# GNN and mixture-of-experts kernel: 28 instead of 20 tiles pass all experts ahead of the choice, their neighbours' column sums move, and stored batches are loaded earlier

## The diff under test

`GROUPS` goes from 5 to 7, so 28 tiles are done in `relations` and 21 are left as tail; `p.rec` holds 28 slots, and the tiles 28 to 48 are loaded into it once its first tenants are normalized, after all 28 stores of `x3b`. The 42 column-sum matmuls of the tail are issued at the end of TensorE's program in `relations`, each pair of tiles when its statistics are ready. `choose_two` also loads gamma, beta and, for the first two done batches, the normalized and the residual rows, and waits for these six transfers. `feed_forward` asks for the two experts' weights first and for b2 behind them; VectorE scales w2 ahead of the first batch and no longer after it. The list of batches becomes done 0, done 1, done 2, tail 0, done 3, tail 1, done 4, done 5, tail 2, done 6, tail 3 to 5.

```diff
@@ -58,7 +58,7 @@
 DBINS, LEAST = 32, 3
 E0, H0 = 32, 64
 E1, H1 = 8, 512
-G, GROUPS = 4, 5
+G, GROUPS = 4, 7
 DONE, TAIL = G * GROUPS, NT - G * GROUPS
 CAPACITY = float(-(-N_NODES * 5 // (4 * E1)))
 NEVER = -3e38
@@ -1325,8 +1325,10 @@
     WIDTH = 2 * WIN - SHARED
     F = H1 // P
     LOCAL = E1 * F
-    FREE = TAIL - DONE
-    assert DONE % 2 == 0 and FREE >= 0
+    FREE = max(TAIL - DONE, 0)
+    REUSED = DONE + FREE
+    X_LOADS = 32 if FREE else 16
+    assert DONE % 2 == 0
     with p.phase() as ctx:
         def sb(n, s, d):
             return ctx.enter_context(nc.sbuf_tensor(n, s, d))
@@ -1364,6 +1366,7 @@
         idx_ready, gathered = ([p.sem(f"rel_{x}{u}") for u in range(2)] for x in ("idx_ready", "gathered"))
         steps_p = p.sem("rel_steps_p")
         x3_done, x3b_ready, tail_ready = p.sem("rel_x3_done"), p.sem("rel_x3b_ready"), p.sem("rel_tail_ready")
+        rows_done, summed_up = p.sem("rel_rows_done"), p.sem("rel_summed_up")
         x3_out = [p.sem(f"rel_x3_out{u}") for u in range(2)]
         t_named, t_ranks = p.sem("rel_t_named"), p.sem("rel_t_ranks")
         t_at, t_window, t_idx, t_rows, t_done, t_steps, t_begin = (
@@ -1401,21 +1404,22 @@
         def _(sp):
             sp.dma_start(b1_rows[:], a["L1_ffn_b1"].rearrange("e (f q) -> (e f) q", q=P)).then_inc(b1_in, 16)
             sp.dma_start(beta[:], bass.AP(tensor=a["L1_ffn_beta"].tensor, offset=0, ap=[[0, P], [1, D]])).then_inc(beta_in, 16)
-            sp.dma_start(p.rec[:, FREE:TAIL, :], moved[:, 0:DONE, :]).then_inc(x_in[0], 16)
-            sp.dma_start(p.rec[:, 0:FREE, :], moved[:, DONE:TAIL, :]).then_inc(x_in[0], 16)
+            sp.dma_start(p.rec[:, FREE:REUSED, :], moved[:, 0:DONE, :]).then_inc(x_in[0], 16)
+            if FREE:
+                sp.dma_start(p.rec[:, 0:FREE, :], moved[:, DONE:REUSED, :]).then_inc(x_in[0], 16)
             for e in range(E1):
                 sp.dma_start(w1[:, e], a["L1_ffn_W1"][e].rearrange("(k q) f -> q k f", q=P)).then_inc(w_in[2 * e // E1], 16)
                 sp.dma_start(w2[:, e * F:(e + 1) * F, :], a["L1_ffn_W2"][e].rearrange("(f q) d -> q f d", q=P)).then_inc(w_in[2 * e // E1], 16)
-            sp.wait_ge(x_in[0], 32)
+            sp.wait_ge(x_in[0], X_LOADS)
             for t in range(DONE):
                 sp.wait_ge(x3b_ready, t + 1)
                 sp.dma_start(moved[:, t, :], x3b[t % 2][:]).then_inc(x3_out[t % 2], 16)
-            for g in range(GROUPS):
+            for g in range(-(-(NT - REUSED) // G)):
+                lo, hi = g * G, min((g + 1) * G, NT - REUSED)
                 sp.wait_ge(xn_ready, g + 1)
-                sp.dma_start(p.rec[:, FREE + g * G:FREE + (g + 1) * G, :],
-                             moved[:, TAIL + g * G:TAIL + (g + 1) * G, :]).then_inc(x_in[1], 16)
+                sp.dma_start(p.rec[:, FREE + lo:FREE + hi, :], moved[:, REUSED + lo:REUSED + hi, :]).then_inc(x_in[1], 16)
                 sp.wait_ge(x_in[1], 16 * (g + 1))
-                sp.sem_inc(tail_ready, G)
+                sp.sem_inc(tail_ready, hi - lo)
 
         @block.gpsimd
         def _(pool):
@@ -1519,6 +1523,13 @@
             with pe.Fori(1, GROUPS - 1) as g:
                 group(g)
             group(GROUPS - 1, True)
+            for t in range(TAIL):
+                pe.wait_ge(rows_done, t // 2 + 1)
+                for k in range(KD):
+                    ins = pe.matmul(p.bank[1 + k][:, 0:1], p.rec[:, t, k * P:(k + 1) * P], p.ms[:, DONE + t, 2:3],
+                                    start=(t == 0), stop=(t == TAIL - 1))
+            ins.then_inc(summed_up, 1)
+            pe.wait_ge(summed_up, 1)
 
         @block.scalar
         def _(act):
@@ -1693,25 +1704,30 @@
                 chain_p.back(PAIR_STEPS)
                 dve.sem_inc(x3_done, 1)
 
-            dve.wait_ge(x_in[0], 32)
+            dve.wait_ge(x_in[0], X_LOADS)
             for u in range(2):
                 dve.sem_inc(x3_out[u], 16)
 
             def pair(i, tail, reused):
                 if reused:
-                    dve.wait_ge(tail_ready, 2 * i + 2 - TAIL)
+                    dve.wait_ge(tail_ready, 2 * i + 2 - REUSED)
                     p.alone(dve)
                 for u in range(2):
                     t = 2 * i + u
                     tile(i, u, t, t - DONE if tail else t + FREE, tail)
                 spread_of(i, 2 * i, 2)
-
-            for lo, hi, tail, reused in ((0, DONE // 2, False, False), (DONE // 2, TAIL // 2, True, False), (TAIL // 2, PAIRS, True, True)):
+                if tail:
+                    dve.sem_inc(rows_done, 1)
+
+            for lo, hi, tail, reused in ((0, DONE // 2, False, False), (DONE // 2, REUSED // 2, True, False), (REUSED // 2, PAIRS, True, True)):
+                if lo == hi:
+                    continue
                 with dve.Fori(lo, hi) as i:
                     pair(i, tail, reused)
-            dve.wait_ge(tail_ready, DONE)
+            dve.wait_ge(tail_ready, NT - REUSED)
             tile(PAIRS, 0, NT - 1, NT - 1 - DONE, True)
             spread_of(PAIRS, NT - 1, 1)
+            dve.sem_inc(rows_done, 1)
             for u in range(2):
                 dve.wait_ge(x3_out[u], 16)
 
@@ -1735,6 +1751,7 @@
         means_ready, w_in, summed, mean_ready, logits_done, steps, exp_ready, exp_done, pair_ready, spread_done = (
             p.sem(f"two_{x}") for x in ("means_ready", "w_in", "summed", "mean_ready", "logits_done", "steps",
                                         "exp_ready", "exp_done", "pair_ready", "spread_done"))
+        ahead = p.sem("two_ahead")
         block = ctx.enter_context(nc.Block())
         logit, e, rw, s, eq, rev, s2, q = (row[:, n, :] for n in range(8))
         pair = one[:, 10:12]
@@ -1743,15 +1760,16 @@
         def _(sp):
             sp.dma_start(wr[:], a["L1_ffn_Wr"].rearrange("(k q) e -> q k e", q=P)).then_inc(w_in, 16)
             sp.dma_start(br[:], a["L1_ffn_br"].rearrange("(o e) -> o e", o=1)).then_inc(w_in, 16)
+            for n, name in enumerate(("L1_ffn_gamma", "L1_ffn_beta")):
+                sp.dma_start(p.gb[:, n], bass.AP(tensor=a[name].tensor, offset=0, ap=[[0, P], [1, D]])).then_inc(ahead, 16)
+            for g in range(2):
+                sp.dma_start(p.xd[g][:], p.xn_table.rearrange("(g j q) d -> g q j d", q=P, j=G)[g]).then_inc(ahead, 16)
+                sp.dma_start(p.x3[g][:], p.x_moved.rearrange("(t q) d -> q t d", q=P)[:, g * G:(g + 1) * G, :]).then_inc(ahead, 16)
+            sp.wait_ge(ahead, 16 * 6)
 
         @block.tensor
         def _(pe):
 
-            for t in range(TAIL):
-                for k in range(KD):
-                    ins = pe.matmul(p.bank[k][:, 0:1], p.rec[:, t, k * P:(k + 1) * P], p.ms[:, DONE + t, 2:3],
-                                    start=(t == 0), stop=(t == TAIL - 1))
-            ins.then_inc(summed, 1)
             pe.wait_ge(means_ready, 1)
             pe.matmul(p.bank[4][:, 0:1], p.ones[:], means[:], start=True, stop=True).then_inc(summed, 1)
             pe.wait_ge(w_in, 32)
@@ -1773,10 +1791,10 @@
             chain = Chain(p, dve, steps)
             dve.tensor_reduce(means[:], p.ms[:, DONE:NT, 3], AX, ALU.add).then_inc(means_ready, 1)
             chain(dve.tensor_reduce(grouped[:], p.sums[:].rearrange("q (g k) -> q k g", k=KD), AX, ALU.add))
-            dve.wait_ge(summed, 2)
+            dve.wait_ge(summed, 1)
             chain(dve.tensor_copy(means[:], p.bank[4][:, 0:1]))
             for k in range(KD):
-                ins = dve.tensor_tensor(sums[:, k:k + 1], p.bank[k][:, 0:1], means[:], ALU.add)
+                ins = dve.tensor_tensor(sums[:, k:k + 1], p.bank[1 + k][:, 0:1], means[:], ALU.add)
             chain(ins)
             chain(dve.tensor_tensor(sums[:], sums[:], grouped[:], ALU.add))
             dve.tensor_scalar(sums[:], sums[:], 1.0 / N_NODES, None, ALU.mult).then_inc(mean_ready, 1)
@@ -1839,6 +1857,7 @@
         while ready and GROUPS - len(ready) < share:
             BATCHES.append(("done", ready.pop(0)))
         BATCHES.append(("tail", n))
+    assert BATCHES[0] == ("done", 0) and BATCHES[1] == ("done", 1)
     with p.phase() as ctx:
         def sb(n, s, d):
             return ctx.enter_context(nc.sbuf_tensor(n, s, d))
@@ -1848,13 +1867,11 @@
         b1_rows = sb("ff_b1_rows", [EF, P], F32)
         b1 = sb("ff_b1", [P, EF], F32)
         b2 = sb("ff_b2", [P, 2, D], F32)
-        gb = sb("ff_gb", [P, 2, D], F32)
+        gb, xd, x3 = p.gb, p.xd, p.x3
         xg = sb("ff_xg", [P, TAIL, D], F32)
         xt = [sb(f"ff_xt{s}", [P, KD, G * P], F32) for s in range(2)]
         gt = [sb(f"ff_gt{s}", [P, EF, G * P], F32) for s in range(2)]
         ye = [[sb(f"ff_ye{s}{n}", [P, G, D], F32) for n in range(2)] for s in range(2)]
-        xd = [sb(f"ff_xd{s}", [P, G, D], F32) for s in range(2)]
-        x3 = [sb(f"ff_x3{s}", [P, G, D], F32) for s in range(2)]
         y = [sb(f"ff_y{s}", [P, G, D], F32) for s in range(2)]
         z = [sb(f"ff_z{s}", [P, G, D], F32) for s in range(2)]
```

(27 more changed lines are left out.)

## What the kernel has to compute

```python
# 6250 nodes, D = 256, 100000 edges, 16 relations
x = x + L1_gnn(layernorm(x))   # transformed[rel_type, src] * norm, summed by dst
x = x + L1_ffn(layernorm(x)[None])

# L1_ffn: batch 1, sequence 6250, F = 512, 8 experts
logits = mean(x, axis=1) @ Wr + br            # one routing decision for all 6250 nodes
rw = softmax(logits); rw = softmax(rw * min(1, capacity / load))
top_w, top_i = top_k(rw, 2); top_w = softmax(top_w)
h = gelu(einsum('nd,edf->enf', xf, W1) + b1)  # exact gelu
y = einsum('enf,efd->end', h, W2) + b2
out = layer_norm(sum over the two chosen experts of top_w * y + x) * gamma + beta
```

## The kernel as it stood

| | us |
|---|---|
| median of 3 runs (lowest to highest) | 3174.28 (3172.42 to 3178.28) |
| profiled execution, own time | 3175.51 |
| its span in the trace | 3173.8 |
| PE busy / DVE busy / ACT busy / POOL busy | 2449.2 / 1760.3 / 850.3 / 1947.8 |
| matmuls of all experts in `relations`, L1492 and L1501, for five groups | 300.6 and 299.8 |
| `rel_rows<-transformed` gathers on POOL, L1437, x799, busy and idle before | 756.0 and 475.3 |

### Profiler output for the unedited kernel

One profiled execution on the slowest core, in us unless ns is written; L12 is line 12 of the kernel. 1 busy time (PEld: TensorE's weight loads), 2 busy tenths in 40 slices (PEclk: granted clock), 3 DMA queues, 4 the chain that ended last, 5 costly groups with the idle time before them and its releaser, 6 DMA issues. The chain is left out here.

```text
span 3173.8 us, 37270 instructions
## 1 busy us (share of the span) xinstructions
PE 2449.2 (77%) x8964; PEld 1576.1 (50%) x8964; DVE 1760.3 (55%) x4135; ACT 850.3 (27%) x1683; POOL 1947.8 (61%) x1900
## 2 busy tenths in 40 slices
PE   4537999999999999999979918999999300004897
PEld 3425566656665666565546505666666200003565
DVE  6776555555556666666640046665555544543664
ACT  2211333333333333333223303333333100002221
POOL 6477555646666777778830057777777777760443
PEclk9767999999999999999989958999999755555999
DMA  7553544445445555555531374555554433332210
GB/s 251 119 172 89 152 136 129 142 148 146 139 143 158 150 148 159 168 159 150 147 98 67 111 257 145 157 152 169 155 156 142 124 105 104 106 98 86 77 56 29
DMA packets 241629, 428.29 MB, mean 135 GB/s; under 512 B 49866, under 2 KB 132418, under 8 KB 241538
## 3 DMA queue, kind: packets, MB, share of 16 engines
q0 software_dynamic: 84608, 232.41, 27.6%
q1 hardware_dynamic: 131250, 171.29, 15.8%
q10 hardware_dynamic: 25680, 23.60, 2.2%
HBM read 271.16 MB, written 155.97 MB: 135 GB/s over the span
## 5 line engine op out<-in xcount | busy, mean ns | idle before, releaser
L810 POOL DMA_INDIRECT gat_rows<-h_table,idx x799 | 901.4, 1128 | 424.5 <-issue 231.3
L1437 POOL DMA_INDIRECT rel_rows<-transformed,rel_idx x799 | 756.0, 946 | 475.3 <-issue 466.5
L1054 PE MATMUL bank<-tr_wr,tr_xt 128*128 128x512 f32 x1568 | 724.0, 600 | 39.1 <-ACT tr_row L903 34.3
L1054 PEld LDWEIGHTS bank<-tr_wr,tr_xt 128*128 128x128 f32 x1568 | 293.4, 191 | 328.9 <-issue 277.6
L1019 PE MATMUL bank<-mo_xt,mo_w 128*128 128x256 f32 (+1 forms) x1600 | 431.8, 393 | 15.2 <-ACT mo_ht L894 13.5
L1626 DVE SCALAR_TENSOR_TENSOR bank<-rel_rows,rel_now,bank 128x256 f32<-128x256 f32 x823 | 403.1, 490 | 40.3
L903 ACT ACTIVATE tr_row<-bank 128x512 f32<-128x512 f32 x392 | 233.8, 597 | 675.8 <-PE bank L1054 662.6
L1037 PE MATMUL bank<-mo_w,mo_ht 128*128 128x256 f32 x1568 | 369.3, 381 | 4.5 <-ACT mo_ht L894 4.5
L1019 PEld LDWEIGHTS bank<-mo_xt,mo_w 128*128 128x128 f32 x1600 | 286.9, 192 | 148.0 <-issue 101.4
L1209 DVE TENSOR_TENSOR gat_rows<-gat_rows 128x1024 f32<-128x1024 f32 (+1 forms) x169 | 254.5, 1529 | 156.2 <-DVEq L1200 156.2
L1037 PEld LDWEIGHTS bank<-mo_w,mo_ht 128*128 128x128 f32 x1568 | 299.1, 191 | 55.5 <-issue 11.0
(11 more groups left out here) (295 smaller groups left out, 2342.2 us busy)
## 6 DMA issues: line engine op xcount, KB each, us to landing
transformed<-tr_row SPq DMA_DIRECT2D x392, 256.0 KB, 2.2
ys<-ex_y ACTq DMA_DIRECT2D x160, 128.0 KB, 2.2
gat_rows<-h_table,idx POOLq DMA_INDIRECT x799
rel_rows<-transformed,rel_idx POOLq DMA_INDIRECT x799
ex_w<-L_ffn_W SPq DMA_DIRECT2D x16, 512.0 KB, 12.2
h_table<-hrow SPq DMA_DIRECT2D x49, 132.0 KB, 2.4
records<-xa SPq DMA_DIRECT2D x49, 132.0 KB
x_moved<-tr_x SPq DMA_DIRECT2D x24, 256.0 KB, 3.2
```

The costliest lines, as they stand in the source:

```text
L810: pool.indirect_dma_start(out=rows[:, column(u, j), :], out_offset=None, in_=p.h_table[:], in_offset=bass.IndirectOffsetOnAxis(ap=idx[u][: ...
L1054: ins = pe.matmul(p.bank[6 + c % 2][:], xt2[:, k, u * P:(u + 1) * P], wr[:, k, m * CW:(m + 1) * CW], start=(k == 0), stop=(k == KD - 1))
L1437: pool.indirect_dma_start(out=rows[:, column(u, j), :], out_offset=None, in_=p.transformed[:], in_offset=bass.IndirectOffsetOnAxis(ap=idx[ ...
```

## Expected

GpSimd's gathers were to pace the relational layer and TensorE the last stage, everything behind that layer lying on the path. Terms -22 - 3 - 5.5 - 59.7 + 2 = -88 us gave 3086 us, range 3076 to 3104.

## Measured

Faster: a run takes 2.7% less time than it did.

| | before | after |
|---|---|---|
| median, us | 3173.35 | 3086.91 |
| lowest to highest of 4 runs, us | 3170.74 to 3178.28 | 3083.65 to 3090.1 |
| span of the profiled execution, us | 3173.8 | 3088.3 |
| ratio to before, 95% interval | | 0.9726, 0.9709 to 0.9743 |

A forecast was written before the change was run, and what follows sets the result against it.

The forecast's parts named there:

- Two more groups are hidden in the relational layer: Relational layer: GpSimd's gathers set the pace, so added matmuls, about 120 us a group, end before the last gather, costing nothing.
- The danger named, slower gathers by denser stores: Gathers behind tile 28: 340 at 0.35 us more each would cost 120 us, ending about 3205 us; chance of slower 0.02.
- Two batches fewer, -59.7 us: Last stage: TensorE, on the chain without a break at 29.9 us a batch, has six tail batches, not eight: -59.7 us.
- The column sums leave the choice: Choice: 24.9 us of matmuls go, about 1 us returns at the layer's end, six transfers cost some 2 us: about -22 us.
- The last stage's start, -3 us: Start of last stage: ScalarE normalizes 21 tiles, not 29, and weights are asked for some 2 us sooner: -3 us.
- The wait for the scaled w2, -5.5 us: Last stage: scaling w2 first removes a wait of 5.5 us: -5.5 us.
- The late reload of tile 28, +2 us: Tile 28's reload starts only after tile 27 is stored, mostly absorbed by VectorE's wait for gathers: +2 us.
- VectorE needs 11 to 15 us for a stored batch and fits between: Last stage: VectorE, at 11 to 15 us a stored batch and about 10 a tail batch, fits between TensorE's batches.
- The rival account: Last stage, from the experiments: VectorE's 13 batches set the pace; five groups would take at most 3107 us; no chance given.

## Looking back

### Why the prediction held, and which of its steps missed

Before the change, TensorE computed the tail tiles of the last stage without a gap from its third batch on, one batch of four in 29.86 us, and VectorE idled 86.2 us there waiting for its results. The cause of the gain is that two of these batches now go through all experts in the relational layer, where TensorE stood idle. With this part alone undone (five groups, all else changed) the kernel took 3143.58 us, 56.7 us more than the changed kernel's 3086.91 us, and its last stage 59.0 us more. The other parts of the change are worth the remaining 29.8 us (3173.35 to 3143.58 us), most of them in the choice. The prediction had 3086 us in a range of 3076 to 3104. Its steps one by one:

- Two more groups are hidden in the relational layer. Right. GpSimd issued 80 gathers in 100 us beside the added matmuls and 81 before without them; from the first gather to VectorE's last statistics it was 1026.65 us before and 1027.69 us after, and 1026.64 us with an eighth group. The danger named, slower gathers by denser stores, did not show, although the DMA engines moved 140 GB/s there in all and not 105.
- Two batches fewer, -59.7 us. Right in mechanism; the stretch from the start of TensorE's third batch to VectorE's last read of a full batch shrank by 57.9 us (168.87 to 110.95). The 1.8 us that lack are mainly TensorE's new wait of 1.6 us for VectorE.
- The column sums leave the choice, a little of them comes back at the end of the relational layer, and the six early transfers cost a wait: -22 us net. Nearly right. The choice fell from 35.46 to 13.25 us, -22.2 us, with a wait of 2.3 us for the transfers, forecast at 2 us. But the net was to hold the hand-over at the end of the layer too, forecast at 1 us, and that cost 1.5 us (1.86 to 3.39 us from the last statistics to the choice), so the net is -20.7 us. With the sums put back the choice took 28.63 us, 15.4 us more, and the kernel 3099.86 us.
- The last stage's start, -3 us. Right, 14.47 to 11.36 us, and both reasons given are needed. With five groups and the weights asked for first it was again 14.47 us, with a wait of 3.3 us for ScalarE, which had 29 tiles to normalize: asking earlier is worth nothing alone. Fewer tiles alone would not do either: before the change TensorE had its weights 13.31 us into the stage (2924.61 - 2911.30) and after it 10.82 us (2904.93 - 2894.11), so without the earlier request some 0.6 us would be left of the 3.1 (an estimate from these rows; no run tested it).
- The wait for the scaled w2, -5.5 us. Mis-sized: it was worth 8.6 us. The prediction counted the idle time of 5.45 us alone. Behind that gap the granted clock was 0.50, the half level, and the batch took 32.85 us and not 29.87 us. Both together: the second batch begins 5.6 us and the third 8.6 us earlier, counted from the first (58.30 to 49.70 us). With the scaling alone put back the last stage grew by 7.55 us. With five groups it was 9.3 us shorter than before the change (262.50 to 253.19 us), but 0.7 us of that lie in the first batch, whose matmuls took 16.05 us there, 16.79 us before and 16.78 us after; over the eight traces they took 15.40 to 16.79 us, and why is open.
- The late reload of tile 28, +2 us. It cost about nothing. It was issued at 2339.73 us, and VectorE still waited 2.60 us for the gathers of tile 28 behind it; GpSimd had no gap there.
- VectorE needs 11 to 15 us for a stored batch and fits between. Only just, and what is left of its slack was not worked out. A stored batch took it 11.6 to 16.8 us, and its idle time for TensorE's results went from 86.2 to 7.5 us, so TensorE waited for it near the end, 1.6 us. Besides, three of its operations on the last full batch took 0.55 to 0.64 us and not 0.17 us beside GpSimd, and the stretch from its last read of a full batch to the end grew from 20.86 to 22.18 us.

So it is in part luck that the sum came out. The scaling's wait was worth 3.1 us more than forecast, and the reload cost 2 us less. Against that stand 3.1 us for VectorE's nearness (1.8 + 1.3), 1.3 us in the net of the choice, and 3.5 us in the two profiles for which no part of the change is known to answer (2.45 us ahead of the first gather, 1.04 us from it to the last statistics). That gives the 85.5 us by which the profiled spans differ, where 88 were forecast.

The rival account, that VectorE's 13 batches set the pace and the gain comes from the other parts of the change, is ruled out by the kernel with five groups, where VectorE waited 82.8 us for TensorE and TensorE nowhere for VectorE. It holds one step on: with eight groups the time was 3079.52 us and the last stage fell by 4.2 us where a batch is 29.86 us, and TensorE waited 25.5 us for VectorE. With the addition of the second expert's stored rows left out besides, which takes work from VectorE only, the time was 3071.74 us and these waits 17.0 us.

The early loads of the first two stored batches' rows are the one tested part of the change that brought nothing: with them back in the last stage, the choice was 2.26 us shorter and the last stage no longer (193.94 against 194.19 us).

### What to carry to other kernels

Work that can move from a stage bound by one engine into another engine's idle time is worth its full time on the chain, until the next engine's slack is used up; that slack is a row of the profile (here VectorE's 86.2 us of waits for TensorE). Divide it by all that a step takes from it, not by the time that the step saves: from five to seven groups the waits fell from 82.8 to 7.5 us, nearly 38 us a group, of which 29.9 us are the batch that TensorE no longer computes there and 7.7 us what VectorE's own work grew by (140.43 to 155.84 us busy, as a stored batch costs it more than a tail batch). By 29.9 us nearly three groups would have paid; two did, and the third brought 4.2 us. A short gap ahead of matmuls costs more than its length if the granted clock falls behind it, here 5.1 us of gap and 2.7 us in the next batch: look at the clock in the stretch after the gap and price the next batch too. A transfer put ahead of a barrier costs its wait there, whatever it saves: ask first whether its reader was on the chain.

### What the runs showed of the hardware

VectorE's small operations stretched to nearly the length of GpSimd's. Timeline of the kernel after:

```profile
3015.79 0.73 POOL L1942 TENSOR_TENSOR ff_xg<-ff_xg,ff_b 128x256 f32<-128x256 f32 x1
3015.94 0.64 DVE L1315 TENSOR_TENSOR ff_root<-ff_root 128x4 f32<-128x4 f32 x1
3016.47 0.73 POOL L1943 TENSOR_TENSOR rec<-rec,gb 128x256 f32<-128x256 f32 x1
3016.61 0.65 DVE L1316 TENSOR_TENSOR ff_root<-ff_root 128x4 f32<-128x4 f32 x1
...
3019.98 0.16 DVE L1315 TENSOR_TENSOR ff_root<-ff_root 128x4 f32<-128x4 f32 x1
3020.17 0.16 DVE L1316 TENSOR_TENSOR ff_root<-ff_root 128x4 f32<-128x4 f32 x1
```

An operation on four elements a partition takes 0.16 us alone and 0.65 us beside GpSimd's additions, and the two engines alternate, one for one. A chain of short operations pays most: nine of the thirteen operations of one inverse root ran so in this batch, 4.3 us more in sum. Not every operation is stretched: four BATCH_NORM_STATS2 took 1.41 us beside the same additions (from 2939.21 us in the kernel before) and 1.40 to 1.41 us elsewhere. The Trainium skill, page "SBUF — State Buffer", section "SBUF: two separate sides", says that GpSimd's operations and those of VectorE with two inputs in SBUF, or in a mode that uses both of its port pairs, take one shared pair of ports under an exclusive lock for a whole instruction; the alternation in the trace agrees. It was there before as well (0.65 us at 2942.56 us), in four operations of the first stored batch, which took 2.66 us from start to start and not 0.81 us. There it was not free either: VectorE worked without a pause from that batch to the scaling of w2, for which TensorE was waiting. In the later batches before the change VectorE had idle time to spare; with seven groups much of it is on the chain of waits.
